# Reordering a step of VectorE and of ScalarE in a two-layer convolution kernel

### What is the reference?

```python
def _gn(v, G=32, eps=1e-5):
    ...
    return ((g - m) / jnp.sqrt(s + eps)).reshape(v.shape)

# layer 0: depthwise 3x3, then three 64x64 channel mixes (softmax(att), pointwise, softmax(global))
x = x + _L0_conv_ref(_gn(x), ...)
# layer 1: 3x3 convolution of signs with signs times a mean
xb = jnp.sign(x)
mean_val = jnp.mean(jnp.abs(wc), axis=(1, 2, 3), keepdims=True)
bw = jnp.sign(wc) * mean_val
x = x + conv(sign(_gn(x)), bw)
```

### What does the change do?

Within VectorE's step, the normalisation moves from behind the layer-0 addition to the end of the step and works one chunk further ahead (chunk t+2 in step t). The addition of layer 1 is split: the left half (both operations) stays, and the right half, with two SBUF inputs, comes behind the statistics of the chunk. Border sums now come behind the batch-norm tuples. Packing comes ahead of the statistics of the next image. On ScalarE the high parts of chunk t+1 come ahead of the signs of chunk t-2. No operation is added or taken away.

```diff
@@ -410,10 +410,10 @@
             square_root(0)
             high_of(0)
             for t in range(ALL):
+                if t + 1 < ALL:
+                    high_of(t + 1)
                 if t + 1 >= LAG:
                     signs_of(t + 1 - LAG)
-                if t + 1 < ALL:
-                    high_of(t + 1)
                 if t >= LAG:
                     round_of(t - LAG)
                 if t % NC == GROUP_STEP and t // NC + 1 < NB:
@@ -690,19 +690,20 @@
 
                 at = place(img, i)
                 here = ring[:, at:at + CE].rearrange("p (s w) -> p w s", s=G)
-                nc.vector.reduce_sum(colp[:, :, i], here[:, 0:W:W - 1, :], AX.X)
+                ins = nc.vector.reduce_sum(colp[:, :, i], here[:, 0:W:W - 1, :], AX.X)
                 for edge, (p0, p1), lo in ((0, LO, at), (NC - 1, HI, at + CE - W)):
                     if i == edge:
                         nc.vector.reduce_sum(sums[p0:p1, img % 2, 1:2], ring[p0:p1, lo:lo + W], AX.X)
-                        nc.vector.tensor_copy(sums[p0:p1, img % 2, 4:6], ring[p0:p1, lo:lo + W:W - 1])
+                        ins = nc.vector.tensor_copy(sums[p0:p1, img % 2, 4:6], ring[p0:p1, lo:lo + W:W - 1])
+                return ins
 
             def stats_piece(p):
                 lo, hi = p * NPIECE, (p + 1) * NPIECE
                 dve.wait_ge(piece_in[p], 32)
                 for i in range(lo, hi):
-                    take_borders(0, i)
                     at = place(0, i)
-                    ins = bn_tuples(ring[:, at:at + CE], i)
+                    bn_tuples(ring[:, at:at + CE], i)
+                    ins = take_borders(0, i)
                 return ins
 
             stats_piece(0)
@@ -779,9 +780,9 @@
             def take_part(g):
                 img, i = divmod(g, NC)
                 dve.wait_ge(ld[g % 2], 32 * ld_count(g))
-                take_borders(img, i)
                 at = place(img, i)
-                bn_tuples(ring[:, at:at + CE], i).then_inc(bn_done, 1)
+                bn_tuples(ring[:, at:at + CE], i)
+                take_borders(img, i).then_inc(bn_done, 1)
 
             def stats_parts(img):
                 steps = Steps(stats_chain, STATS_STEPS, img)
@@ -863,24 +864,31 @@
                                                          op1=ALU.add)
                 ins.then_inc(pk_rdy, 1)
 
-            def add_layer1(img, ch):
-                n = img * NC + ch.i
+            def halves(img, ch):
+
                 at = place(img, ch.i)
                 here = ring[:, at:at + CE].rearrange("p (s w) -> p s w", s=G)
+
+                return (here, rnd[:].bitcast(I16)[:, :, 0:2 * HW:2],
+                        psL[:, ch.par, 0:G * HW].rearrange("p (s w) -> p s w", s=G))
+
+            def add_left(img, ch):
+                n = img * NC + ch.i
+                here, right, left = halves(img, ch)
                 if n > 0:
                     dve.wait_ge(y_rdy, n)
                 dve.wait_ge(rnd_rdy, n + 1)
-
-                left = psL[:, ch.par, 0:G * HW].rearrange("p (s w) -> p s w", s=G)
-                sumb = rnd[:].bitcast(I16)[:, :, 0:2 * HW:2]
-                nc.vector.scalar_tensor_tensor(out=here[:, :, HW:W], in0=sumb, scalar=wmean[:, 0:1],
-                                               in1=here[:, :, HW:W], op0=ALU.mult, op1=ALU.add)
-                nc.vector.scalar_tensor_tensor(out=left, in0=sumb, scalar=-PACK,
+                nc.vector.scalar_tensor_tensor(out=left, in0=right, scalar=-PACK,
                                                in1=psB[:, ch.par, 0:G * HW].rearrange("p (s w) -> p s w", s=G),
                                                op0=ALU.mult, op1=ALU.add).then_inc(suma_rdy, 1)
                 dve.wait_ge(suma_rdy, n + 1)
                 nc.vector.scalar_tensor_tensor(out=here[:, :, 0:HW], in0=left, scalar=wmean[:, 0:1],
-                                               in1=here[:, :, 0:HW], op0=ALU.mult,
+                                               in1=here[:, :, 0:HW], op0=ALU.mult, op1=ALU.add)
+
+            def add_right(img, ch):
+                here, right, left = halves(img, ch)
+                nc.vector.scalar_tensor_tensor(out=here[:, :, HW:W], in0=right, scalar=wmean[:, 0:1],
+                                               in1=here[:, :, HW:W], op0=ALU.mult,
                                                op1=ALU.add).then_inc(y_rdy, 1)
 
             def of(g):
@@ -894,18 +902,24 @@
 
 
 
+
             normalise(*of(0))
+            normalise(*of(1))
             for t in range(ALL):
                 img, a = divmod(t, NC)
                 if t > 0:
                     add_layer0(*of(t - 1))
-                if t + 1 < ALL:
-                    normalise(*of(t + 1))
                 if t > LAG:
-                    add_layer1(*of(t - LAG - 1))
+                    add_left(*of(t - LAG - 1))
                 for g in parts_at(t):
                     if g < ALL:
                         take_part(g)
+                if t > LAG:
+                    add_right(*of(t - LAG - 1))
+                if a == 0:
+                    mean_of_x1(img)
+                if t + 1 >= LAG:
+                    pack(*of(t + 1 - LAG))
                 if img + 1 < NB:
                     if a == AGGR_STEP:
                         stats_parts(img + 1)
@@ -913,16 +927,16 @@
                         stats_of_group(img + 1)
                     elif a == SCALE_STEP:
                         scale_of_group(img + 1)
-                if a == 0:
-                    mean_of_x1(img)
-                if t + 1 >= LAG:
-                    pack(*of(t + 1 - LAG))
+                if t + 2 < ALL:
+                    normalise(*of(t + 2))
             add_layer0(*of(ALL - 1))
-            add_layer1(*of(ALL - LAG - 1))
+            add_left(*of(ALL - LAG - 1))
+            add_right(*of(ALL - LAG - 1))
             for g in range(ALL + 1 - LAG, ALL):
                 pack(*of(g))
             for g in range(ALL - LAG, ALL):
-                add_layer1(*of(g))
+                add_left(*of(g))
+                add_right(*of(g))
 
 
 def kernel(x, L0_conv_depthwise_weights, L0_conv_pointwise_weights, L0_conv_attention_weights,
```

### What did one profiled run look like?

How to read it: one execution, slowest core, us unless ns; L and a number is a source line. 1 busy time by engine, 2 the same in 40 slices (tenths; PEclk the granted TensorE clock), 3 DMA queues, 4 the chain that set the end, 5 groups by cost and what they waited for, 6 DMA issues and landing times.

```text
span 1945.5 us, 81090 instructions
## 1 busy us (share of the span) xinstructions
PE 1807.5 (93%) x35562; PEld 1531.9 (79%) x35562; DVE 1667.6 (86%) x2578; ACT 1275.6 (66%) x1367; POOL 535.5 (28%) x285
## 2 busy tenths in 40 slices
PE   0099999999999999999999999999999999999997
PEld 0077777988876776899978787799997777799996
DVE  5568889888898889888898888988889888988887
ACT  2066776777666776677766677677766677677774
POOL 0032222223222222222222232223323222232221
PEclk9999999999999999999999999999999999999999
DMA  9925555555655565556555556556655565433223
GB/s 205 220 68 152 151 151 133 152 157 152 151 126 153 151 151 142 142 152 151 151 131 153 141 151 151 132 150 155 152 151 136 151 151 151 106 78 76 76 76 99
DMA packets 279270, 271.50 MB, mean 140 GB/s; under 512 B 16576, under 2 KB 278848, under 8 KB 279104
## 3 DMA queue, kind: packets, MB, share of 16 engines
q1 hardware_dynamic: 279104, 269.23, 55.1%
HBM read 134.95 MB, written 134.22 MB: 138 GB/s over the span
## 4 chain that ended last, share of the span: by engine, by line
PE 82%; DVE 9%; SPq 3%; issue 3%; ACT 2%; DMA 1%; DVEq 0%; ACTq 0%
PE psA L484 71%; PE psB L484 11%; SPq L249 3%; DVE ring L850 1%; DVE bnt L685 1%; ACT xh L365 1%; DVE ring L876 1%; DVE aggr L791 1%; DVE xc L842 1%; DVE sums L697 1%; DVE psL L878 1%; DMA ring<-in_x 1%; ACT xn L361 1%; DVE ring L882 1%; SPq L256 0%
## 5 line engine op out<-in xcount | busy, mean ns | idle before, releaser
L484 PE MATMUL psA<-xh,W 64*64 64x512 f16 (+1 forms) x19456 | 1670.5, 361 | 37.3 <-ACT xh L365 30.8
L484 PEld LDWEIGHTS psA<-xh,W 64*64 64x64 f16 x19456 | 1176.2, 106 | 194.7 <-issue 50.7
L484 PE MATMUL psA<-xl,W 64*64 64x512 f16 (+1 forms) x9984 | 1144.8, 361 | 0.3 <-issue 0.3
L301 POOL TENSOR_TENSOR xl<-xc,xn 128x1024 f16<-128x1024 f32 (+2 forms) x264 | 532.6, 2019 | 1331.4 <-ACT xn L361 1331.4
L484 PEld LDWEIGHTS psA<-xl,W 64*64 64x64 f16 x9984 | 635.0, 106 | 81.9 <-issue 1.5
L484 PE MATMUL psB<-pk,W 64*64 64x512 f16 (+3 forms) x5568 | 638.0, 341 | 3.4 <-DVE pk L861 2.3
L384 ACT ACTIVATE sg<-ring,columns 128x1024 f16<-128x1024 f32 (+2 forms) x270 | 297.3, 1106 | 510.8 <-DVE ring L850 494.4
L365 ACT ACTIVATE xh<-xc 64x1024 f16<-64x1024 f32 (+1 forms) x528 | 543.1, 1031 | 9.5
L850 DVE SCALAR_TENSOR_TENSOR ring<-psA,columns,ring 128x1024 f32<-128x1024 f32 x256 | 328.5, 1283 | 213.0 <-PE psA L484 213.0
L484 PEld LDWEIGHTS psB<-pk,W 64*64 64x64 f16 x5568 | 340.9, 106 | 29.1 <-issue 9.1
L685 DVE BATCH_NORM_STATS2 bnt<-ring 128x6 f32<-128x512 f32 x512 | 326.5, 680 | 0.1
(11 more groups left out here) (90 smaller groups left out, 139.1 us busy)
## 6 DMA issues: line engine op xcount, KB each, us to landing
out_y<-ring SPq DMA_DIRECT2D x512, 256.0 KB, 3.2
ring<-in_x SPq DMA_DIRECT2D x448, 256.0 KB, 4.0
ring<-in_x SPq DMA_DIRECT2D x32, 512.0 KB, 13.9
pk<-in_w1T SPq DMA_DIRECT2D x2, 144.0 KB, 8.0
ring<-in_w1n SPq DMA_DIRECT2D x2, 144.0 KB, 7.9
grp<-in_same_group SPq DMA_DIRECT2D x1, 64.0 KB, 6.2
ring<-in_dw SPq DMA_DIRECT2D x2, 2.2 KB, 5.8
ring<-in_att SPq DMA_DIRECT2D x1, 16.0 KB, 2.0
```

What stands on the lines that cost most here:

```text
L301: ins = nc.gpsimd.tensor_tensor(xl[:, slot:slot + rows, 1:W + 1], xc[:, j:j + rows], xn[:, k:k + rows, 1:W + 1], ALU.subtract)
L484: mm = pe.matmul(bank[out0:out0 + C, c0:c1], weights[src0:src0 + C, :], src[src0:src0 + C, slot:slot + rows, width[0]:width[0] + width[1]] ...
```

### What were the times without the change?

| | before |
|---|---|
| median of 3 runs | 1948.15 us |
| profiled execution, its own time | 1947.49 us |
| its span | 1945.5 us |
| TensorE matmuls busy | 1807.5 us, 93% |
| VectorE busy | 1667.6 us, 86% |
| ScalarE busy | 1275.6 us, 66% |
| GpSimd busy | 535.5 us, 28% |
| mean granted TensorE clock | 0.994 |
| 16 DMA engines, hardware queue | 55.1% of the span |

### What was predicted before the run?

TensorE was taken to bound the kernel at 6.93 us per ordinary step; only the excess at image changes could shrink, 5.5 us x 7 = 38 us gained. Predicted 1910 us, range 1895 to 1938.

### Faster or slower?

Change in run time: -1.7%.

The changed kernel takes 1913.33 us (median of 4 runs, 1911.98 to 1914.54) against 1947.36 us of the kernel before (4 runs, 1945.4 to 1950.78). The ratio is 0.9831, with a 95% interval of 0.9815 to 0.9846: 34 us less. The profiled execution of the changed kernel has a span of 1912.4 us.

What follows compares the result with a forecast made beforehand.

Steps and rivals of the forecast that it cites:

- TensorE's larger tolerance: Delay of VectorE borne before TensorE waits, at image changes: from 1.4 us to about 4.5; predicted gain 38 us.
- an ordinary step is bound by TensorE: Ordinary step: 6.93 us with TensorE busy throughout, VectorE at 6.07; reordering inside it cannot shorten it.
- the high parts end 3.2 us after TensorE's chunk: ScalarE's queue: normalised chunk ready a step earlier, so high parts end about 3.2 us after TensorE's chunk, before 5.6.
- about 4.5 us of delay are borne: Between high parts' end and TensorE's wait: tolerance for a late VectorE becomes about 4.5 us, from 1.4.
- the border copy falls from 1.29 to near 0.2 us: VectorE, one per edge step: copy probably waits for GpSimd's subtraction, which will be over by then; 1.29 us to near 0.2.
- The backlog over four steps: VectorE at an image change: backlog near 3 us left where 5.4 stood.
- the excess of 53 us: Between first and last layer-0 additions: 1819.4 us against 1766 at TensorE's pace; about 7.6 us for each of seven image changes.
- the predicted 1 to 2 us: At each image change: the part of the 7.6 us excess expected to remain.
- The 5.5 us: At each of seven image changes: the expected gain, 38 us in all.
- loads might come too late for the earlier statistics: Ring slots, 2.1 us less between freeing and reading: VectorE waits for loads, 26 us lost, about 1965 us; chance of slower 0.06.

### Why was the prediction right, and where it was off?

The prediction was 1910 us (1895 to 1938), faster, by TensorE's larger tolerance for a late VectorE at the image changes. Measured were 1913.33 us, 34 us less than before.

The main cause of the gain is that tolerance. At an image change VectorE, which then also works out the statistics of the next image, took 33.1 us for four steps (32.9 at most of the others), where TensorE's pace gives 27.7. Before, the high parts of the next chunk were made only after VectorE's addition and the signs, and TensorE stopped after a delay of 1.4 us beyond VectorE's idle 0.8. With the normalised chunk ready a step earlier and the high parts first on ScalarE, VectorE's backlog is carried and worked off while TensorE keeps going. Four microseconds of useless VectorE work put into one ordinary step of each image cost the kernel before 16.4 us; in the changed kernel they cost 0.8 us by the medians, which is within the noise, and 0.14 us an image in the trace. TensorE's waits for the high parts fell from 22.1 to 0.7 us between 100 and 1880 us. With them went, in the profiled execution, four drops of the granted clock from 2.4 to 1.2 GHz behind these waits, some 1.6 us each. The prediction had no term for the clock: what it cost lay inside the excess that it read from the trace.

Two things work together in these 34 us. With the high parts earlier, but VectorE's other operations in their old order, the late steps are as long as before (32.9 us for four) and the kernel gains 16.6 us. In the changed kernel the four steps have also become 2 us shorter (30.85 us), since VectorE's operations no longer wait for GpSimd. That shorter backlog was not tried with the old tolerance, so how much it would give alone is not shown.

- That an ordinary step is bound by TensorE and gains nothing: right, 6.93 us before and after.
- That the high parts end 3.2 us after TensorE's chunk instead of 5.6: right, 3.3 us in the trace. That about 4.5 us of delay are borne, where 1.4 were: borne out in so far as 4.26 us of added work cost 0.14 us an image. The two figures are not counted alike, though. With VectorE's idle time in an ordinary step they are 2.2 us before (0.8 and 1.4, and 2.2 were absorbed) and 4.6 after (0.95 and 3.65); without it 1.4 and 3.65.
- That the border copy falls from 1.29 to near 0.2 us because it had waited for GpSimd: right, 0.16 us; the old copies ended at 990.80 and 1000.71, GpSimd's subtractions at 990.78 and 1000.69. The backlog over four steps, predicted near 3 us, is 3.1 (30.85 us against 27.7).
- The step that missed in size: the excess of 53 us was put down to seven image changes, 7.6 us each. Only 44.0 us lay there; 9.4 us were short pauses of TensorE in the middle of images, and 7.5 us of those remain. Of the 44.0, 31.4 were gained, and 12.6 (1.8 each) remain. The gain is 4.5 us a change, not 5.5. That 1.8 us fall in the predicted 1 to 2 us is in part luck: the prediction gave no working for them, and TensorE's waits for the high parts make up only 0.7 us of the 12.6. The 5.5 us also lie just below what the prediction's own terms give (7.6 less 1 to 2, so 5.6 to 6.6), which brought it nearer to the measured time.
- That loads might come too late for the earlier statistics and make the kernel slower: only a trace of it. Inside the steps VectorE waited for loads for 2.7 us in all (5 times, 0.8 us at most), where it had not before; no wait of TensorE's is put down to it.

What the prediction did not have is why the third part of the change was needed. It counted the reordered two-input operations as a small saving. The same two moves on normalisation and high parts, without moving the right half of layer 1, the border sums and packing, gave 1928.09 us, a ratio of 0.9902: with the high parts earlier, GpSimd's subtraction begins just as the right half used to, and one of the two waits for the other (the right half took 2.60 us instead of 0.74). Moving those operations alone gave 1941.65 us, a ratio of 0.9989, no difference that could be told: the right half then met the subtraction, and VectorE's work grew. With ScalarE's old order alone put back the kernel took 2034.88 us, because the moved right half then runs into the subtraction in every step, and VectorE needs 7.36 us a step. With the normalisation alone put back it took 1996.67 us, for another reason: the high parts wait for the normalisation, the signs stand behind them, and packing waits 0.74 us for the signs in every step, which makes 7.15 us. The three parts are one schedule, and their effects do not add. How the 15 us between 1928.09 and 1913.33 divide between right half, packing and border sums was not tried. In the trace of the slower of the two TensorE waits 8.4 us for the packed signs and, behind its first chunk, 4.2 us for the high parts, in that of the changed kernel not at all for the first and 0.7 us for the second.

The Trainium skill, "SBUF — State Buffer", section "Who interferes with whom", says that a VectorE instruction with two SBUF inputs contends with a GpSimd instruction that reads SBUF, that the port pair which the two engines share is an exclusive lock, and that the order of issue decides who blocks. The runs agree, in both directions: right half 2.60 us when it came second, subtraction 2.62 us instead of 2.07 when that came second. The left half, which reads one input from PSUM (0.69 and 0.75 us), was as long beside the subtraction as alone, as the same section has it for an instruction with at most one SBUF input outside the two-port modes. Two SBUF inputs are not the only case, however: the border copy has one, and it too took 1.29 us beside the subtraction and 0.16 us clear of it.

### What carries over to other kernels?

Where the bounding engine waits only in bursts, at the phase changes, look beyond the amount of work: ask how late the feeding engine may be before the bounding one stops, and lengthen that by working one item further ahead and by putting what the bounding engine waits for first in every queue. It can be measured directly by adding a few microseconds of unused work to an ordinary step. After such a move look again at what now runs side by side: a producer that starts earlier can meet another engine's operation in every step, and a move that is right in one schedule is a loss in another: the right half behind the statistics belongs to the fastest kernel here, and in the slowest it lengthens every step.

### What was not expected of the hardware?

- The collision goes by order and works in both directions. A start 0.01 us later made the right half last 2.60 us, a start 0.06 us earlier left it at 0.74 and stretched GpSimd's subtraction by 0.55 us. The one that comes second waits for the end of the other: in three kernels the right half lasted 2.60, 2.26 and 1.23 us and ended each time 0.54 or 0.55 us after the subtraction did. Two engines fed by one event can so fall into a pattern of alternating steps, here 7.70 and 6.17 us, whose mean hides that hardly anything is left for a burst.
- A VectorE operation that waits in this way is shown as busy, not idle. VectorE's busy time was 1870.8 us in the slowest of these kernels and 1595.4 in the fastest, for the same instructions; busy time alone would have called it a heavier load.
- Some steps into some images TensorE pauses for 1 to 3 us in all, with "issue" as the only releaser, in every kernel here whose step is 6.93 us (three intervals of 7.35, 8.03 and 7.29 us in the changed one). In the traces of the eight kernels all 39 such pauses of 0.3 us and more end 2.2 to 3.1 us after a packet of 16 KB on the instruction queue q8 starts. So TensorE probably waits there for program code that comes late; no run tried it.
- Equal waits did not lower the clock equally. In one execution of the kernel before TensorE waited 1.88 or 1.89 us at six image changes, and its granted clock fell behind four of them.
